# Turning the second normalised x of twelve batches by DMA in feed-forward instead of by TensorE in attention

## The diff under test

From batch 4 on `YT` and `ytev` are dropped from the lines of TensorE and ScalarE, and `xn2` is written straight to `x_rows`, which takes the place of `xt_all` with tokens on partitions. Feed-forward's groups 2 to 7 are rounded and split in that layout, and two DMA transposes a group, of 512 KB each, issued by the sync engine, write the two parts turned into `xq`. Gate's first eight pieces are taken in another order, the first two chunks in turn, so that each group of tokens is used by two chunks before the next is wanted. The weights of the third chunk are loaded one slot before they are used. Some semaphores are joined, which changes no wait.

```diff
+BY_ROWS = 4
@@ steps_of_line
+        if name in ("YT", "ytev") and b >= BY_ROWS:
+            continue
@@ attend
+        def normed_again(i):
+            return xn2 if i < BY_ROWS else x_rows[:, i // 2, TT * (i % 2):TT * (i % 2 + 1), :]
...
-                    act.activation(xn2[:, g, :], x2[:, g, :], ACT.Identity, bias=shift2[:, g:g + 1],
+                    act.activation(normed_again(i)[:, g, :], x2[:, g, :], ACT.Identity, bias=shift2[:, g:g + 1],
                                    scale=rstd2[:, g:g + 1]).then_inc(xn2_ready, 1)
@@ feed_forward
+TURNED = BY_ROWS * SEQ // N
+GATE_ORDER = [PIECES * (t % 2) + t // 2 for t in range(2 * PIECES)] + list(range(2 * PIECES, NP))
+GATE_SLOT = {c: s for s, c in enumerate(GATE_ORDER)}
...
+        x_lows = ring(0, 8, F16, "p (b c t) -> p b c t", b=2, c=DC)
+        x_highs = Kilo(qg)(88, 8, F16, "p (b c t) -> p b c t", b=2, c=DC)
@@ sync
                 if m >= 2:
-                    sp.wait_ge(filled, PIECES * (m - 1))
+                    sp.wait_ge(filled, 2 * PIECES - 1 if m == 2 else PIECES * (m - 1))
...
+            def turn_x(n):
+                sp.wait_ge(xq_ready, n + DC)
+                for part, src in enumerate((x_highs, x_lows)):
+                    sp.dma_start_transpose(xq[:, part, n].rearrange("p c (r t) -> p (c r) t", t=P),
+                                           src[:, n % 2].rearrange("p c t -> p (c t)")).then_inc(x_turned[n % 2], 16)
...
             load_set(0)
             for s in range(NP):
+                if s < PIECES - 1:
+                    turn_x(2 * s + 2)
+                    turn_x(2 * s + 3)
                 if s == SUM_SLOTS[1] - 2:
                     load_set(1)
-                if s % PIECES == 0 and s > 0:
+                if s == 2 * PIECES - 1:
+                    load_w(2)
+                if s % PIECES == 0 and s > PIECES:
                     load_w(s // PIECES + 1)
@@ tensor
-                    if m == 0 and n > 0:
+                    if m == 0 and 0 < n < TURNED:
                         pe.wait_ge(xq_ready, n + DC)
+                    elif m == 0 and n > 0:
+                        pe.wait_ge(x_turned[n % 2], 32 * ((n - TURNED) // 2 + 1))
@@ scalar
-                if n >= 2:
+                if n >= TURNED + 2:
+                    act.wait_ge(x_turned[n % 2], 32 * ((n - TURNED) // 2))
+                elif n >= 2:
                     act.wait_ge(xq_ready, n - 1 + DC - 1)
-                act.activation(x_steps[:, n % 2], xt_in[:, n], ACT.Copy, scale=sc["x_per"]).then_inc(x_rounded, 1)
+                if n < TURNED:
+                    act.activation(x_steps[:, n % 2], xt_in[:, n], ACT.Copy, scale=sc["x_per"]).then_inc(x_rounded, 1)
+                else:
+                    act.activation(x_steps[:, n % 2].rearrange("p c (r f) -> p r c f", f=P),
+                                   x_rows[:, n].rearrange("p r (c f) -> p r c f", f=P), ACT.Copy,
+                                   scale=sc["x_per"]).then_inc(x_rounded, 1)
...
                 if s + 1 < PIECES:
                     round_x(2 * s + 2)
+                if s == 0:
+                    round_x(3)
+                evacuate(s)
+                if 0 < s < PIECES - 1:
                     round_x(2 * s + 3)
-                evacuate(s)
@@ vector
+                if n >= TURNED:
+                    link(dve.tensor_copy(x_highs[:, n % 2], x_steps[:, n % 2]))
+                    dve.tensor_tensor(x_lows[:, n % 2], x_steps[:, n % 2], x_highs[:, n % 2], ALU.subtract).then_inc(xq_ready, 1)
+                    return
```

More of the change, by code:

```diff
@@ L183, in attend @@
         qg = Kilo(keep["qg"])
-        xt_all = keep["xt_all"]
+        xt_all, x_rows = keep["xt_all"], keep["x_rows"]
         raw_w = qg(0, 32, F32, "p (m c o) -> p m c o", m=4, c=DC)
@@ L284, in attend @@
         w_dequantised, parts_stored = sem("w_dequantised"), sem("parts_stored")
-        dve_step, act_step = sem("attn_dve_step"), sem("attn_act_step")
+        dve_step = keep["dve_step"]
         block = ctx.enter_context(nc.Block())
@@ L428, in _ @@
         def _(dve):
-            done = Tally()
+            done = keep["dve_done"] = Tally()
             def link(ins):
@@ L554, in _ @@
                         dve.wait_ge(xn2_ready, TT * (i + 1))
-                        dve.tensor_reduce(keep["x2_peaks"][:, i:i + 1], xn2[:, :, :].rearrange("p t d -> p (t d)"), AX.X,
+                        dve.tensor_reduce(keep["x2_peaks"][:, i:i + 1], normed_again(i)[:, :, :].rearrange("p t d -> p (t d)"), AX.X,
                                           ALU.max, apply_absolute_value=True).then_inc(x2_peaked, 1)
@@ L559, in _ @@
                             dve.wait_ge(xn2_ready, TT * i + t + 1)
-                            dve.tensor_reduce(keep["x2_peaks"][:, i + t:i + t + 1], xn2[:, t, :], AX.X, ALU.max,
+                            dve.tensor_reduce(keep["x2_peaks"][:, i + t:i + t + 1], normed_again(i)[:, t, :], AX.X, ALU.max,
                                               apply_absolute_value=True).then_inc(x2_peaked, 1)
@@ L946, in feed_forward @@
         xq = wide(0, 64, F16, "p (s n c t) -> p s n c t", s=2, n=NG, c=DC)
-        xt_in = keep["xt_all"]
+        xt_in, x_rows = keep["xt_all"], keep["x_rows"]
         spread = rest(4, 1, F32)[:, 0:P]
@@ L972, in feed_forward @@
         down_banks = banks[:, :, :, :].rearrange("p (g a) h n -> p g (a h) n", g=2)
-        x_scaled, x_rounded, xq_ready = sem("x_scaled"), sem("x_rounded"), sem("xq_ready")
+        row_backed, x_rounded, xq_ready = sem("row_backed"), sem("x_rounded"), sem("xq_ready")
+        x_turned = [sem(f"x_turned{b}") for b in range(2)]
         w_in = [sem(f"w_in{b}") for b in range(2)]
@@ L984, in feed_forward @@
         joined, top_spread, top_ready = sem("joined"), sem("top_spread"), sem("top_ready")
-        u_backed = sem("u_backed")
-        g_scaled, u_scaled = sem("g_scaled"), sem("u_scaled")
+        g_u_scaled = sem("g_u_scaled")
         gate_in = [sem(f"gate_in{b}") for b in range(2)]
@@ L1001, in feed_forward @@
         down_filled, summed = sem("down_filled"), sem("summed")
-        y_stored = [sem(f"y_stored{t}") for t in range(TG)]
-        dve_step = sem("dve_step")
+        y_stored = keep["y_stored"]
+        dve_step = keep["dve_step"]
         block = ctx.enter_context(nc.Block())
@@ L1017, in is_kept @@
         def is_kept(s):
-            return s < NP and s % 2 == 0
+            return s < NP and GATE_ORDER[s] % 2 == 0
         stage_uses = [s for s in range(2 * NP) if not is_kept(s)]
@@ L1028, in stage_of @@
             if is_kept(s):
-                return kept[:, s // 2, :]
+                return kept[:, GATE_ORDER[s] // 2, :]
             if s >= NP + KEPT_FROM:
@@ L1038, in was_stored @@
         def was_stored(eng, s):
-            k = stage_turn[s if s < NP else NP + SLOT_OF[s - NP]]
+            k = stage_turn[GATE_SLOT[s] if s < NP else NP + SLOT_OF[s - NP]]
             eng.wait_ge(stored[k % 3], 16 * (k // 3 + 1))
@@ L1121, in store_piece @@
                 k = stage_turn[s]
-                dst = gate_pieces[s // PIECES, s % PIECES] if s < NP else up_pieces[UP_ORDER[s - NP]]
+                dst = gate_pieces[divmod(GATE_ORDER[s], PIECES)] if s < NP else up_pieces[UP_ORDER[s - NP]]
                 sp.dma_start(dst, stage_of(s)).then_inc(stored[k % 3], 16)
@@ L1276, in piece @@
             def piece(s):
-                m, j = divmod(s, PIECES)
+                m, j = divmod(GATE_ORDER[s] if s < NP else s, PIECES)
                 if s >= NP:
@@ L1372, in evacuate @@
                 act.wait_ge(filled, s + 1)
-                m = s // PIECES if s < NP else IC + UP_ORDER[s - NP][0]
+                m = GATE_ORDER[s] // PIECES if s < NP else IC + UP_ORDER[s - NP][0]
                 if not is_kept(s) and s < NP + KEPT_FROM:
@@ L1380, in evacuate @@
                                scale=row_back[:, m:m + 1]).then_inc(staged, 1)
-            act.wait_ge(x_scaled, 1)
+            act.wait_ge(row_backed, 1)
             round_x(0)
@@ L1412, in load_early @@
                 act.dma_start(shaped(unit, place_of(unit)), up_of(unit)).then_inc(u_in[j], 16)
-            act.wait_ge(u_backed, 1)
+            act.wait_ge(row_backed, 2)
             for t in range(NP):
@@ L1423, in _ @@
                     if c == 0:
-                        act.wait_ge(g_scaled, 1)
+                        act.wait_ge(g_u_scaled, 1)
                         act.activation(crest_gate[:, :], crest[:, 0:1], ACT.Copy, scale=sc["g_per"]).then_inc(crest_step, 1)
@@ L1431, in _ @@
                     else:
-                        act.wait_ge(peaked, c + 1)
+                        act.wait_ge(peaked, GATE_SLOT[c] + 1)
                         src = kept[:, c // 2, :]
@@ L1453, in _ @@
             sizes(21)
-            act.wait_ge(u_scaled, 1)
+            act.wait_ge(g_u_scaled, 2)
             for k, unit in enumerate(unit_order):
@@ L1500, in _ @@
         def _(dve):
-            done = Tally()
+            done = keep["dve_done"]
```

(15 more changed lines are left out.)

## What the kernel has to compute

```
x = x + cross_attention(layernorm(x), ctx, ctx)      # 16 batches, 256 tokens, width 512, 16 heads, rope, causal
x = x + ffn(layernorm(x))

def ffn(x):                                          # act_qdq: one scale for the whole tensor, 16 bits
    x = act_qdq(x)
    up = act_qdq(x @ lpbq_dequant(w_up).T)           # 4-bit weights in blocks of 32, inner width 1536
    gate = act_qdq(x @ lpbq_dequant(w_gate).T)
    gate = act_qdq(gate * fixed_qdq_u16(sigmoid(gate)))
    o = act_qdq(gate * up)
    return o @ lpbq_dequant(w_down).T
```

## Where the time went without the edit

| what | value |
|---|---|
| time, median of 3 runs | 1466.08 us (1464.41 to 1467.42) |
| the profiled execution | 1461.69 us, its span 1459.9 us |
| busy over the span | PE 1361.1 us (93%), DVE 1181.3 us (81%), ACT 966.2 us (66%), POOL 361.9 us (25%) |
| gate's and up's matmuls, 96 pieces of 24 | 498.6 us busy, 5.19 us a piece |
| `ytev`, one evacuation (L677), at the end of attention | 0.57 to 0.60 us |
| last batch's second turn ends, feed-forward's first load is issued | 639.0 us, 639.3 us |
| gate's first matmul | 644.3 us |
| splitting one group of 512 tokens on VectorE (L1516, L1517) | 0.686 and 1.226 us |
| the last such split starts | 662.9 us |
| granted TensorE clock | 0.978 over the span, 1.00 from 20 to 620 us |

### One profiled run, no edit

How to read it: one execution, slowest core, us unless ns; L and a number is a source line. 1 busy time by engine, 2 the same in 40 slices (tenths; PEclk the granted TensorE clock), 3 DMA queues, 4 the chain that set the end, 5 groups by cost and what they waited for, 6 DMA issues and landing times.

```text
span 1459.9 us, 26532 instructions
## 1 busy us (share of the span) xinstructions
PE 1361.1 (93%) x10084; PEld 779.4 (53%) x10084; DVE 1181.3 (81%) x1921; ACT 966.2 (66%) x2027; POOL 361.9 (25%) x454
## 2 busy tenths in 40 slices
PE   5899999999999999989999999999999319999999
PEld 5667777777766677654444444444444104444444
DVE  7978899999999988866888887888899998655441
ACT  7988989898989888764422224999889883222200
POOL 1555555555555555510111110000000000000000
PEclk9999999999999999999999999999999759999999
DMA  6011111212211111144333333766789999666632
GB/s 254 30 59 59 67 73 74 73 74 73 74 68 47 56 45 45 56 148 161 107 136 117 129 118 137 253 242 242 253 309 321 405 394 358 226 234 237 219 101 87
DMA packets 101567, 224.89 MB, mean 154 GB/s; under 512 B 8768, under 2 KB 21184, under 8 KB 99776
## 3 DMA queue, kind: packets, MB, share of 16 engines
q1 hardware_dynamic: 100864, 219.00, 42.1%
q10 hardware_dynamic: 576, 4.19, 0.8%
HBM read 140.32 MB, written 82.84 MB: 153 GB/s over the span
## 4 chain that ended last, share of the span: by engine, by line
PE 33%; DVE 10%; issue 6%; ACT 5%; DMA 2%; SPq 0%; POOL 0%; POOLq 0%; ACTq 0%; DVEq 0%
PE ffn_banks L1322 17%; PE ffn_banks L1300 16%; DVE qg L1647 4%; ACT qg L1434 2%; DVE ffn_peaks L1524 2%; DMA ffn_ring<-gates_dram 2%; ACT ffn_ring L1438 1%; ACT ffn_rest L1379 1%; DVE ffn_rest L1645 1%; DVE ffn_ring L1625 1%; DVE ffn_rest L1624 0%; DVE ffn_wide L1517 0%; DMA signs_dram<-qg 0%; ACT ffn_ring L1362 0%; DVE ffn_rises L1522 0%
## 5 line engine op out<-in xcount | busy, mean ns | idle before, releaser
L1300 PE MATMUL ffn_banks<-ffn_wide,ffn_rest 128*128 128x512 f16 x2304 | 498.6, 379 | 1.4 <-DVE ffn_wide L1517 1.4
L1300 PEld LDWEIGHTS ffn_banks<-ffn_wide,ffn_rest 128*128 128x128 f16 x2304 | 225.5, 98 | 274.4 <-issue 2.0
L1322 PE MATMUL ffn_banks<-ffn_rest,ffn_wide 128*128 128x512 f16 x1152 | 248.8, 379 | 0.8 <-DVE ffn_wide L1682 0.8
L647 ACT ACTIVATE qg<-score_banks,neg_max 128x128 f32<-128x128 f32 (+1 forms) x512 | 208.4, 463 | 5.0 <-DVE neg_max L518 5.0
L1322 PEld LDWEIGHTS ffn_banks<-ffn_rest,ffn_wide 128*128 128x128 f16 x1152 | 112.6, 98 | 136.8 <-DVE ffn_wide L1682 1.1
L421 POOL TENSOR_TENSOR qg<-qg,per_sum 128x256 f32<-128x256 f32 x127 | 110.1, 867 | 232.7 <-DVE per_sum L522 232.7
L1477 ACT ACTIVATE ffn_u_steps<-ffn_ring,ffn_scales 128x1024 int16<-128x1024 f32 x48 | 55.0, 1148 | 151.3 <-DMA ffn_ring<-ups_dram 133.6
L1379 ACT ACTIVATE ffn_rest<-ffn_banks,ffn_row_back 128x1024 f32<-128x1024 f32 x66 | 72.8, 1104 | 90.4 <-PE ffn_banks L1300 86.8
L423 POOL TENSOR_TENSOR qg<-qg,per_sum 128x512 f32<-128x512 f32 x127 | 132.6, 1044 | 0.0
L647 ACT ACTIVATION_READ_ACCUMULATOR qg<-score_banks,neg_max 128x1 f32 x512 | 128.6, 251 | 0.0
L656 ACT ACTIVATE pt<-ring_banks 128x512 f32<-128x512 f32 x128 | 72.5, 622 | 30.1 <-PE ring_banks L798 30.1
(11 more groups left out here) (204 smaller groups left out, 2659.6 us busy)
## 6 DMA issues: line engine op xcount, KB each, us to landing
ffn_ring<-ups_dram SPq DMA_DIRECT2D x44, 512.0 KB, 5.9
ups_dram<-ffn_rest SPq DMA_DIRECT2D x42, 512.0 KB, 3.7
ffn_wide<-ups_dram SPq DMA_DIRECT2D x13, 1024.0 KB, 14.0
gates_dram<-ffn_rest SPq DMA_DIRECT2D x24, 512.0 KB, 2.6
ffn_ring<-gates_dram SPq DMA_DIRECT2D x24, 512.0 KB, 4.8
signs_dram<-qg SPq DMA_DIRECT2D x24, 512.0 KB, 4.5
qg<-signs_dram SPq DMA_DIRECT2D x48, 256.0 KB, 7.5
ffn_rest<-w_parts_dram SPq DMA_DIRECT2D x36, 256.0 KB, 4.5
```

What stands on the lines that cost most here:

```text
L647: last = act.activation(prob[:, s % 2, h, lo:hi], score_banks[:, h, lo:hi], ACT.Exp, bias=neg_max[:, s % 2, part, h:h + 1], accum_out=row_ ...
L1300: last = pe.matmul(banks[:, pair_of(s), half, :], w[:, m % 2, wp, c, :], xq[:, xp, n, c, :], start=(k == 0), stop=(k == 3 * DC - 1))
L1322: last = pe.matmul(down_banks[:, g % 2, t, :], oq[:, g % 2, op, m, t * P:(t + 1) * P], w_down[:, wp, wk, c], start=(start and k == 0), sto ...
```

## On the chip

The kernel now needs 1.2% more time.

| | before | after |
|---|---|---|
| median of 4 runs | 1466.75 us (1464.41 to 1467.96) | 1482.34 us (1481.44 to 1483.41) |
| ratio to before | | 1.0115, 95% interval 1.0103 to 1.0128 |
| profiled execution, its span | 1461.69 us, 1459.9 us | 1483.41 us, 1481.6 us |
| gate's first matmul starts | 644.3 us | 645.3 us |
| idle time of TensorE before gate's and up's matmuls | 1.4 us | 18.0 us |

The kernel became slower by 1.15%, which is 16.9 us of 1466.75; the two medians lie 15.6 us apart.

The account below looks back on a forecast made before the run. The prediction took TensorE, busy 98.29 us of 100, as attention's bound: 1466 us, minus 11 gained there, plus 5 for waits at the start of feed-forward, gives 1460 us, range 1452 to 1484 us.

Parts of the forecast that it names:

- the price of the transposes: Start of feed-forward: twelve 512 KB DMA transposes before gate's first two chunks, 3 to 4 us of wait plus 1 to 2 us.
- the late load of the third chunk's weights: In gate: loading these weights late, together with waits for later token groups, adds 1 to 2 us.
- The gain in attention: Attention, twelve of sixteen batches: 96 transposes off TensorE are 14.9 us, three quarters of it taken, 11 us gained.
- The fallback of the prediction: Attention: VectorE keeps all its work, and a batch 1.2 us shorter lifts it to about 93%, so three quarters is taken.
- 3 to 4 us of wait for the first group: Gate's start: group 2's transposes queue behind the 3,072 KB load, land about 657 to 659 us, wanted at 654.7 us.
- The assumed 2.7 us a transpose: Gate's start: 2.7 us per DMA transpose, from a plain 512 KB store; four, partly overlapped, fit in 10.4 us.
- The rival that I had named: Gate's first pieces: transposes take about 6 us of queue each, waits some 40 us, end about 1495 us; slower side 0.29.

## Review

### Why the prediction was wrong

The prediction was 1460 us, 6 us faster than before, with a chance of 0.56 of being faster. The kernel took 1482.34 us against 1466.75, 1.15% slower. That is inside the stated range of 1452 to 1484 us, but the range reached so far up for slow transposes, which are not what cost most; that it held is luck. Two steps failed, and the price of the transposes was put too low.

**The main cause: late weights.** Of the 16.9 us lost, 12 come from one wait that is not for the turned x. Gate's new order uses two chunks at once, so the third chunk's weights, 256 KB, can be loaded only near the end of the first two (before the change it was issued 11.9 us ahead of the load named next). That slot is also the one in which the sync engine issues the second 3,072 KB load of raw weights, and the code issues that first. The 256 KB took 12.6 us to land, TensorE waited 9.44 us, and the first 28 matmuls behind the wait took 8.96 us instead of 6.2, with a granted clock of 0.74 from 705 to 720 us. With the two issues changed about and nothing else, the kernel went from 1.0115 to 1.0033 of before, and the 256 KB landed in 3.5 us. The prediction had put "the late load of the third chunk's weights" and the later groups' waits together at 1 to 2 us, from no row. What was needed to size it was there: `SUM_SLOTS[1] - 2` and `2 * PIECES - 1` in the diff are both 7 (`PIECES` is 4, `SUM_SLOTS[1]` is 9), and before the change a load of 3,072 KB took 12.1 us to land. I had even used that row, for the first such load and not for the second. The Trainium skill, "DMA: Bandwidth & Descriptors", section "Two DMAs through the same engine are not ordered", says that descriptors within one queue of a DMA engine start in order; by that the small load starts only behind the large one, and the trace agrees, with 12.6 us to landing behind it and 3.5 us in front of it.

**The gain in attention.** The prediction took TensorE as the bound because it was busy 98.29 us of 100, and counted 11 us of the 14.9 us taken from it. The step is wrong. With attention's part of the change alone the kernel was 1.6 us faster (ratio 0.9989, 0.9979 to 0.9998), and thirteen batches took 487.8 us in the changed kernel and 487.4 before. TensorE is the limit only in part of a batch. The second turn of x stood elsewhere, just ahead of scores that can't start until ScalarE's exponents are done: it ended 0.09 us behind them, and without it TensorE waits 0.65 us at that place. Leaving out about the same TensorE time, 1.3 us a batch, in the products for V and in the projection made the kernel 10.7 us faster (8.5 us by the medians). Which step of the other engines sets the pace in the rest of a batch stays open. The fallback of the prediction, that VectorE at 90% would be next, is no better: 1 us a batch less of its maximum changed nothing (ratio 0.9999). The Trainium skill, "Perfetto Trace Analysis", section "Identifying the Most-Contended Engine", tells to optimise the engine with the highest occupancy first, and to judge TensorE not by its matmuls' busy share but by MFU, its operations against its peak, and the busy share of its weight loads. By weight loads, 70.39 us of 100 from 200 to 300 us, TensorE would stand behind VectorE with 90.26 us. This case's runs don't bear that choice out: the cut of 1.0 us a batch on VectorE brought nothing, and the same engine TensorE gave 1.6 us in one place and 10.7 us in another.

**The price of the transposes** was about right in its first part and too low in the rest. Forecast were 3 to 4 us of wait for the first group, behind the first 3,072 KB load; it was 4.19 us. The three later waits add 2.5 us. Left out of the sum was the clock: the 12 matmuls behind the first wait took 4.24 us instead of 2.75. Together the transposes cost 8.6 to 8.9 us, as the kernel timed without them shows. The assumed 2.7 us a transpose held for the queue's pace, not for its latency: they were issued about every 2.0 to 2.7 us when their data was ready, and landed 4.6 to 4.8 us after issue in the median; the first, behind the large load, after 7.6 us. The rival that I had named, 6 us of queue each and 40 us of waits, did not come about. The Trainium skill, "DMA: Bandwidth & Descriptors", section "Latency and other measured facts", has an effective 261 GB/s for a transpose whose middle dimension is not contiguous, and about 350 to 400 GB/s for a contiguous one. By that page 512 KB take an estimated 2.0 us, or 1.3 to 1.5 us. The trace's pace of 2.0 to 2.7 us is near the first and not the second.

**What the sum should have been:** about -4 us for what the rest of the change brings (with the third chunk's weights issued first and no DMA transposes the kernel took 0.9972 of before), +12 for the weights, +9 for the transposes. Of those 4 us attention's part alone accounts for 1.6; I haven't shown where the others come from, and the intervals (0.9979 to 0.9998 and 0.9959 to 0.9986) overlap.

### What to carry to other kernels

- A TensorE that is busy 98% of the time need not be the bound. Ask of the very instructions that go: does what follows them wait for them, or for something that ends at about the same time? Where the other inputs of the next step come within 0.1 us of it, as here, the time can be refilled by a wait.
- When a change moves a load, list what the same queue issues in that slot. A small transfer that is needed soon goes ahead of a large one that is needed late: changing two issues about was worth 12 us.
- Count a wait of TensorE with what the clock takes behind it: 9.4 us of wait cost 12, of which the trace has 2.8 us in slower matmuls.

### What the runs showed of the hardware

- A DMA transpose of 512 KB from SBUF to SBUF kept the sync engine busy for 1.4 to 2.6 us in ten of twelve cases, 3.71 us in one, and 5.65 us while a 3,072 KB load was ahead of it, where most plain issues took 0.3 to 0.5 us. The twelve held the sync engine's stores of gate's pieces until 686.9 us; without them the first such store was issued at 663.6 us.
- A load of 256 KB issued right behind a 3,072 KB load in the same queue landed after 12.6 us, and issued right ahead of it after 3.5 us.
- The granted clock was 0.50 from 707 to 712 us, the lower of its two levels, and 0.74 from 705 to 720 us behind an idle stretch of 9.44 us, and 1.00 from 705 to 720 us in the kernels in which that wait was gone or lay earlier.
